# Three float16 products for the first bank of stage 1 in three of eight groups

**Profiler page.** How to read it: one execution, slowest core, us unless ns; L and a number is a source line. 1 busy time by engine, 2 the same in 40 slices (tenths; PEclk the granted TensorE clock), 3 DMA queues, 4 the chain that set the end, 5 groups by cost and what they waited for, 6 DMA issues and landing times.

```text
span 1670.5 us, 52042 instructions
## 1 busy us (share of the span) xinstructions
PE 1639.4 (98%) x20610; PEld 1631.1 (98%) x20610; DVE 1433.8 (86%) x2644; ACT 1252.9 (75%) x2114; POOL 1263.6 (76%) x1549
## 2 busy tenths in 40 slices
PE   6899999999999999999999999999999999999998
PEld 5899999999999999999999999999999999999998
DVE  6898888888888888888888888888888888888874
ACT  4577777777777777777777777777777777777775
POOL 4677777777777777777777777777777777777775
PEclk8999999999999999999999999999999999999999
DMA  9999999999999999999999999999999999999966
GB/s 282 355 344 338 329 335 334 330 330 328 333 334 332 329 330 329 342 329 327 332 330 331 329 329 331 336 332 326 332 335 330 328 330 329 336 332 330 334 176 177
DMA packets 667072, 540.29 MB, mean 323 GB/s; under 512 B 8272, under 2 KB 536784, under 8 KB 666832
## 3 DMA queue, kind: packets, MB, share of 16 engines
q10 hardware_dynamic: 528416, 268.45, 55.3%
q1 hardware_dynamic: 138416, 268.52, 49.3%
HBM read 268.50 MB, written 268.44 MB: 321 GB/s over the span
## 4 chain that ended last, share of the span: by engine, by line
PE 96%; DVE 2%; DMA 0%; issue 0%; ACT 0%; POOL 0%; SPq 0%; DVEq 0%; POOLq 0%; ACTq 0%
PE t_ps L453 55%; PE y_ps L467 13%; PE y_ps L469 13%; PE y_ps L470 13%; DVE part_stats L222 1%; DVE x_ring L302 1%; DMA x_ring<-x_dram 0%; ACT th L351 0%; PE chain_ps L480 0%; ACT t_sb L351 0%; POOL tl L402 0%; SPq L200 0%; DVE chain_ps L237 0%; POOL first_rest L425 0%; POOL bf_parts L429 0%
## 5 line engine op out<-in xcount | busy, mean ns | idle before, releaser
L402 POOL TENSOR_TENSOR tl<-t_sb,th 128x1024 f16<-128x1024 f32 x512 | 1093.9, 2137 | 350.5 <-ACT t_sb L351 188.8
L453 PE MATMUL t_ps<-dct,x_ring 128*128 128x128 f32 x8192 | 1030.6, 279 | 10.8 <-DMA x_ring<-x_dram 5.8
L351 ACT ACTIVATE th<-t_ps,inverse 128x512 f16<-128x512 f32 x1024 | 704.8, 688 | 374.0 <-PE t_ps L453 363.4
L453 PEld LDWEIGHTS t_ps<-dct,x_ring 128*128 128x128 f32 x8192 | 959.2, 193 | 11.6 <-ACT t_sb L351 5.8
L302 DVE SCALAR_TENSOR_TENSOR x_ring<-y_ps,undo,x_ring 128x1024 f32<-128x1024 f32 x513 | 656.7, 1280 | 183.5 <-PE y_ps L470 183.3
L467 PE MATMUL y_ps<-dh,th 128*128 128x128 f16 x4096 | 713.0, 219 | 2.4 <-POOL tl L402 1.4
L470 PE MATMUL y_ps<-dh,tl 128*128 128x128 f16 x4096 | 713.3, 219 | 0.0
L469 PE MATMUL y_ps<-dl,th 128*128 128x128 f16 x4096 | 713.2, 219 | 0.0
L351 ACT ACTIVATE t_sb<-t_ps,inverse 128x512 f32<-128x512 f32 x1024 | 706.0, 689 | 0.0
L222 DVE BATCH_NORM_STATS2 part_stats<-x_ring 128x6 f32<-128x512 f32 x1024 | 652.5, 680 | 4.0 <-DMA x_ring<-x_dram 4.0
L467 PEld LDWEIGHTS y_ps<-dh,th 128*128 128x128 f16 x4096 | 401.7, 98 | 4.7 <-issue 1.7
(11 more groups left out here) (25 smaller groups left out, 206.9 us busy)
## 6 DMA issues: line engine op xcount, KB each, us to landing
out_dram<-x_ring ACTq DMA_DIRECT2D x255, 1024.0 KB, 9.7
x_ring<-x_dram SPq DMA_DIRECT2D x254, 0.5 KB, 9.7
x_ring<-x_dram SPq DMA_DIRECT2D x4, 512.0 KB, 6.4
out_dram<-x_ring ACTq DMA_DIRECT2D x1, 512.0 KB, 5.7
out_dram<-x_ring ACTq DMA_DIRECT2D x2, 256.0 KB, 5.0
dct<-dct_dram SPq DMA_DIRECT2D x1, 64.0 KB, 1.9
```

The source lines that it names most:

```text
L351: last = nc.scalar.activation(into, t, ACT.Identity, scale=inverse[:, b, 1, i:i + 1])
L402: nc.gpsimd.tensor_tensor(tl[:, g % SPLIT_RING, :], t_sb[:, g % T_RING, :], th[:, g % SPLIT_RING, :], ALU.subtract).then_inc(tl_done, 1)
L453: last = nc.tensor.matmul(t_ps[n % T_BANKS][:, i % (BANK // P) * P:(i % (BANK // P) + 1) * P], x_ring[:, s, i * P:(i + 1) * P], dct[:, :], ...
```

**Old kernel.**

| what | value |
|---|---|
| median of 3 runs | 1673.47 us |
| the profiled execution's own time | 1672.27 us |
| its span | 1670.5 us |
| mean granted TensorE clock | 0.995 |
| TensorE (PE) busy | 1639.4 us, 98% |
| VectorE (DVE) busy | 1433.8 us, 86% |
| GpSimd (POOL) busy | 1263.6 us, 76% |
| ScalarE (ACT) busy | 1252.9 us, 75% |
| DMA, read and written | 540.29 MB, mean 323 GB/s |
| chain that ended last | PE 96%, of it stage 1 (L453) 55%, stage 2 13% + 13% + 13% |

**Task.**

```python
x = normal(16, 256, 128, 128) float32         # B, C, H, W
def _gn(v, G=32, eps=1e-5):                   # groups of 8 channels
    g = v.reshape(B, G, C // G, H, W)
    m, s = g.mean(axis=(2, 3, 4)), g.var(axis=(2, 3, 4))
    return ((g - m) / sqrt(s + eps)).reshape(v.shape)
y   = einsum('bchw,vw->bchv', _gn(x), Wx)     # 128-point DCT along w
out = einsum('bchv,kh->bckv', y, Wy)          # 128-point DCT along h
return x + out
```

**Modification.** In places 3, 5 and 7 of each batch from the fifth on (61 batches, 183 groups, here called halved), the first bank of stage 1, four of the group's eight images, no longer multiplies float32 x by the float32 matrix. Three steps ahead, ScalarE writes x times the group's scale as float16 (`xh`, 128x512), and VectorE writes x times the scale minus `xh` as float16 (`xl`, 128x512) in one operation, placed between the residual and the statistics. TensorE then runs three float16 matmuls for each of these images with `dh` and `dl`, and ScalarE's two copies of that bank use the constant 1/64 as scale. `xh` and `xl` have two places each; both writers wait until the group that last used the place has finished its first bank.

```diff
@@ -42,6 +42,8 @@
 T_BANKS = 3
 SPLIT_RING = 3
 STAGE2_LAG = 2
+X_RING_HALVES = 2
+X_SPLIT_LAG = 3
 RESIDUAL_LAG = 2
 T_GAIN = 64.0
 D_GAIN = 64.0
@@ -62,6 +64,8 @@
 CHAIN_AHEAD = 7
 STATS_AHEAD = CHAIN_AHEAD + BATCH
 SINGLE_LOADS = 4
+HALVED_PLACES = (3, 5, 7)
+FIRST_HALVED_BATCH = 4
 CHAIN = 17
 BF_PARTS = 3
 SPLIT = 4
@@ -112,6 +116,8 @@
         t_sb = sbuf("t_sb", [P, T_RING, COLS], F32)
         th = sbuf("th", [P, SPLIT_RING, COLS], F16)
         tl = sbuf("tl", [P, SPLIT_RING, COLS], F16)
+        xh = sbuf("xh", [P, X_RING_HALVES, BANK], F16)
+        xl = sbuf("xl", [P, X_RING_HALVES, BANK], F16)
         dct = sbuf("dct", [P, P], F32)
         dh = sbuf("dh", [P, P], F16)
         dl = sbuf("dl", [P, P], F16)
@@ -149,6 +155,9 @@
         waits_passed = sem("waits_passed")
         root_done = sem("root_done")
 
+        xh_done = sem("xh_done")
+        xl_done = sem("xl_done")
+
         t_done = sem("t_done")
         t_copied = sem("t_copied")
         tl_done = sem("tl_done")
@@ -181,6 +190,20 @@
 
         def chain_first(m):
             return FIRST_CHAINS[m] if m < len(FIRST_CHAINS) else starts[m] - CHAIN_AHEAD
+
+        def halved(g):
+            m, _, i = place_in_batch(g)
+            return m >= FIRST_HALVED_BATCH and i in HALVED_PLACES
+
+        halved_groups = [g for g in range(groups) if halved(g)]
+        halved_number = {g: k for k, g in enumerate(halved_groups)}
+
+        def x_split_at(g):
+            return g + X_SPLIT_LAG if g + X_SPLIT_LAG in halved_number else None
+
+        def last_user(g):
+            k = halved_number[g]
+            return halved_groups[k - X_RING_HALVES] if k >= X_RING_HALVES else None
 
         chain_starting = {chain_first(m): m for m in range(len(FIRST_CHAINS), len(sizes))}
 
@@ -285,6 +308,15 @@
                                                           in1=mean[:, 0:n], op0=ALU.mult, op1=ALU.mult)
                 last.then_inc(chain_done, 1)
 
+            def low_of_x(g):
+                (_, b, i), k = place_in_batch(g), halved_number[g] % X_RING_HALVES
+                dve.wait_ge(xh_done, halved_number[g] + 1)
+                if last_user(g) is not None:
+                    dve.wait_ge(t_done, 2 * last_user(g) + 1)
+                nc.vector.scalar_tensor_tensor(out=xl[:, k, :], in0=x_ring[:, slot(g), 0:BANK],
+                                               scalar=inverse[:, b, 1, i:i + 1], in1=xh[:, k, :],
+                                               op0=ALU.mult, op1=ALU.subtract).then_inc(xl_done, 1)
+
             def residual(g):
                 m, _, i = place_in_batch(g)
                 if i == 0:
@@ -317,6 +349,8 @@
                 chain_at(g, 0)
                 if inside(g - RESIDUAL_LAG):
                     residual(g - RESIDUAL_LAG)
+                if x_split_at(g) is not None:
+                    low_of_x(x_split_at(g))
                 chain_at(g, 1)
                 for ahead in range(*FIRST_STATS.get(g, (g + STATS_AHEAD, g + STATS_AHEAD + 1))):
                     if inside(ahead):
@@ -347,10 +381,19 @@
                     halves = [th[:, g % SPLIT_RING, cols], t_sb[:, g % T_RING, cols]]
                     t = t_ps[n % T_BANKS][:, :]
                     act.wait_ge(t_done, n + 1)
+                    gain = 1.0 / D_GAIN if bank == 0 and halved(g) else inverse[:, b, 1, i:i + 1]
                     for into in halves:
-                        last = nc.scalar.activation(into, t, ACT.Identity,
-                                                    scale=inverse[:, b, 1, i:i + 1])
+                        last = nc.scalar.activation(into, t, ACT.Identity, scale=gain)
                     last.then_inc(t_copied, 1)
+
+            def high_of_x(g):
+                (m, b, i), k = place_in_batch(g), halved_number[g] % X_RING_HALVES
+                act.wait_ge(chain_done, m * CHAIN + 12)
+                if last_user(g) is not None:
+                    act.wait_ge(t_done, 2 * last_user(g) + 1)
+                    act.wait_ge(xl_done, halved_number[g] + 1 - X_RING_HALVES)
+                nc.scalar.activation(xh[:, k, :], x_ring[:, slot(g), 0:BANK], ACT.Identity,
+                                     scale=inverse[:, b, 1, i:i + 1]).then_inc(xh_done, 1)
 
             def store(g):
                 s = slot(g) // PAIR
@@ -385,6 +428,8 @@
                 if m is not None:
                     take_root(m)
                 copy_t(g)
+                if x_split_at(g) is not None:
+                    high_of_x(x_split_at(g))
             store(groups - PAIR - 1)
             store_part(groups - 2, 0, IMAGES)
             store_part(groups - 1, 0, IMAGES // 2)
@@ -445,14 +490,24 @@
             def stage1(g):
                 s = slot(g)
                 pe.wait_ge(*arrival(g))
+                if halved(g):
+                    pe.wait_ge(xl_done, halved_number[g] + 1)
                 for i in range(IMAGES):
                     n = 2 * g + i // (BANK // P)
                     first = i % (BANK // P) == 0
                     if first and n >= T_BANKS:
                         pe.wait_ge(t_copied, n - T_BANKS + 1)
-                    last = nc.tensor.matmul(t_ps[n % T_BANKS][:, i % (BANK // P) * P:(i % (BANK // P) + 1) * P],
-                                            x_ring[:, s, i * P:(i + 1) * P], dct[:, :],
-                                            start=first, stop=True, skip_group_check=True)
+                    cols = slice(i % (BANK // P) * P, (i % (BANK // P) + 1) * P)
+                    into = t_ps[n % T_BANKS][:, cols]
+                    if halved(g) and i < BANK // P:
+                        k = halved_number[g] % X_RING_HALVES
+                        nc.tensor.matmul(into, xh[:, k, cols], dh[:, :], start=first, stop=False, skip_group_check=True)
+                        nc.tensor.matmul(into, xh[:, k, cols], dl[:, :], start=False, stop=False, skip_group_check=True)
+                        last = nc.tensor.matmul(into, xl[:, k, cols], dh[:, :], start=False, stop=True,
+                                                skip_group_check=True)
+                    else:
+                        last = nc.tensor.matmul(into, x_ring[:, s, i * P:(i + 1) * P], dct[:, :],
+                                                start=first, stop=True, skip_group_check=True)
                     if (i + 1) % (BANK // P) == 0:
                         last.then_inc(t_done, 1)
 
```

**Predicted.** TensorE was taken to bound the kernel, with VectorE level with it after the change. A gain of 45.8 us less 2 for a brush with VectorE gave 1630 us, between 1625 and 1643; faster by over 0.2% given 0.93.

**Effect.** Change in run time: -2.4%.

| what | before | after |
|---|---|---|
| median | 1673.44 us (1672.32 to 1674.09, 4 runs) | 1632.33 us (1631.16 to 1633.55, 4 runs) |
| ratio | | 0.9756, 95% interval 0.9742 to 0.977 |
| span of the profiled execution | 1670.5 us | 1631.8 us |
| mean granted TensorE clock | 0.995 | 0.998 |

A forecast was written before the change was run, and what follows sets the result against it.

The forecast's parts named there:

- TensorE sets the pace: Steady state: TensorE is busy every microsecond from 800 to 1000 us; a group takes 3.18 us of it.
- 45.8 us for the products: Stage 1 on TensorE: four images in each of 183 groups change price, 732 x 0.0625 = 45.8 us saved.
- An image so costs 0.230 us in float32: Stage 1 on TensorE: one image costs 0.230 us in float32, against 0.1675 us as three float16 products.
- for a brush with VectorE: 2 us taken off the 45.8 us gain, for VectorE having almost no room left beside TensorE.
- VectorE level with TensorE: VectorE's batch of 8 groups: 22.8 us plus three new operations, 24.6 to 24.7 us, against TensorE's 24.69.
- ScalarE and the transfers: ScalarE has room for three writes of about 0.69 us a batch; transfers rise from 329 to about 340 GB/s.
- The forecast's way to a slower end: VectorE's new operation takes the whole residual's time: 26.6 us a batch, about 1745 us; slower given 0.04.

**Why the forecast held, and which of its terms was off.**

**TensorE sets the pace: right, and it still does.** After the change TensorE is busy in 799.97 of 800 us in mid-run, and the profile shows no wait of it there. The measured gain, 41.1 us, is the shorter work of TensorE, and no other cost or gain shows beside it: with the float16 products alone, and neither ScalarE nor VectorE writing their operands, the kernel took 1631.83 us against 1632.33 with all of the change; with the two writers alone and stage 1 left in float32 it took 1673.12 us, the time before the change.

**45.8 us for the products: the mechanism right, the term too large by 4.6 us.** The step that was off is "An image so costs 0.230 us in float32", which divided the 1.84 us of a whole stage 1 by its 8 images. That time holds a part that is paid once for each float32 run, an unbroken string of float32 records on TensorE: the first record, behind float16 products, takes 0.165 us until the next one starts, where every later one takes 0.112. In a halved group (one of the 183 whose first four images go as float16 products) the 8 float32 records that are left take 0.945 us, more than half of 1.84; the four images taken out give back 0.895 us, not 0.92. The float16 side was priced right: 12 products take 0.67 us, 4 x 0.1675. So a halved group saves 0.225 us, not 0.25, and 183 of them save 41.2 us. That each float32 run has this price was shown by making more of them: with float16 and float32 images taking turns in halved groups, three more float32 runs in each, a lone float32 image took 0.28 us instead of 0.224, and the time rose by 28.9 us to 1661.18.

**2 us taken off "for a brush with VectorE": no such cost shows.** Taking VectorE's and ScalarE's new work away moved the time by half a microsecond, within the spread. The forecast of 1630 us came within 2.3 us of 1632.33 in part by luck: a gain 4.6 us too large and a cost of 2 us that didn't come partly cancelled.

**VectorE level with TensorE: right, though its operation was sized too short.** The forecast gave it 0.60 to 0.65 us, and its record lasts 952 ns in the mean. Where it doesn't start while GpSimd's long subtraction `tl` runs (57 of 183), the record lasts 743 ns and the next operation starts about 0.66 us after its start: that is its own occupation, close to the forecast. The other 126 last 1047 ns in the mean, about 0.3 us of it waiting for GpSimd. Without the operation VectorE waits for 2.03 us in a batch of 8 groups; three times 0.66 us nearly fill that. The added waiting did no harm that shows, because it takes up room and no more. Its size follows the room: a batch is 24.83 us long after the change and the operation lasts 920 ns in mid-run; with float16 and float32 images taking turns a batch is 25.30 us and the operation 1072 ns; with the two writers alone 25.49 us and 1136 ns. Against the change as it is, the batch grows by 0.47 and 0.66 us, three operations by 0.46 and 0.65. (Batch lengths are the distance between VectorE's reciprocals, one a batch, over 47 to 49 batches.)

**ScalarE and the transfers: right.** The forecast gave ScalarE's new operation 0.69 us and had the transfers follow. The operation takes 737 ns, and the profile shows no wait of TensorE for ScalarE from 400 to 1200 us. The transfers went from 329 to 340 GB/s in the stretch from 800 to 1000 us.

**The forecast's way to a slower end** was that VectorE's operation takes as long as the whole residual, 1.28 us, and costs 1.2 us a batch. With the writers alone the operation did come near that, 1164 ns over the run, and the kernel took 1673.12 us: a length that holds waiting, here about 0.42 us of it (1164 against 743 ns), can't be added up as work. What a VectorE operation of more than 0.66 us of own work would cost was not tried.

**What to carry to other kernels.**

Price work that is taken out by the difference between two strings of it of different length in the trace, not by a mean over one: what is paid once a string, here 0.05 us at the first float32 record behind float16 products, stays and is paid whole. Keep products of one type together on TensorE: taking turns cost this kernel 28.9 us. An engine that shows no idle time isn't yet the limit: look whether the engine ahead of it is dense too, and whether some operation has become longer than its shortest instance: that excess can be waiting inside the record, as it was here.

**What the runs showed of the hardware.**

**Going over from float16 to float32 costs TensorE about 0.05 us, the way back nothing that shows.** Inside an unbroken run of float32 records a float32 image of 128x128 takes 0.224 us, two records of 0.112; alone between float16 products it takes 0.28 us. The chain of waits shows at which end the difference stands. The last three records of such a run, after the change:

```profile
781.93 0.34 PE t_ps L509 x3
782.27 0.06 PE y_ps L522
```

and the first five of a run, with float16 and float32 images taking turns in halved groups:

```profile
715.35 0.06 PE y_ps L525
715.40 0.61 PE t_ps L509 x5
```

Three last records take 0.34 us, 0.112 each. Five first ones take 0.61 us, where five of 0.112 would take 0.56. Start to start, in the median from 400 to 1200 us, the first record behind a float16 product takes 0.165 us, every later one 0.112, the last ahead of a float16 product too, and float16 products keep 0.056 us beside either kind. Why the first one takes longer, no experiment shows.

**A VectorE operation with two operands in SBUF and a GpSimd operation hold each other up.** After the change, timeline of VectorE, 800 to 827 us (start us, us, engine, line):

```profile
813.61 1.19 DVE L316 SCALAR_TENSOR_TENSOR xl<-x_ring,inverse,xh 128x512 f16<-128x512 f32 x1
814.72 1.27 DVE L245 BATCH_NORM_STATS2 part_stats<-x_ring 128x6 f32<-128x512 f32 x2
...
820.52 0.74 DVE L316 SCALAR_TENSOR_TENSOR xl<-x_ring,inverse,xh 128x512 f16<-128x512 f32 x1
```

and of GpSimd in the same stretch:

```profile
812.12 2.13 POOL L447 TENSOR_TENSOR tl<-t_sb,th 128x1024 f16<-128x1024 f32 x1 [0.77 <-ACT t_sb L386]
814.21 0.65 POOL L456 TENSOR_TENSOR x_ring<-x_ring,dc_shift 1x8 f32<-1x8 f32 x1
...
817.86 0.20 POOL L456 TENSOR_TENSOR x_ring<-x_ring,dc_shift 1x8 f32<-1x8 f32 x1
...
820.49 0.18 POOL L468 CAST bf_parts<-sum_of_spreads 128x8 bf16<-128x8 f32 x1
820.75 0.58 POOL L470 TENSOR_TENSOR first_rest<-sum_of_spreads,bf_parts 128x8 f32<-128x8 f32 x1
```

At 813.61 VectorE's operation meets GpSimd's `tl`, which runs to 814.25, and lasts 1.19 us: it ends at 814.80, 0.55 us after `tl`. GpSimd's next addition, of eight elements, then takes 0.65 us instead of 0.20: it ends 0.06 us after VectorE's operation. Over the run, 126 of the 183 operations start while `tl` runs; all but one of them end 0.54 to 0.55 us after it. At 820.52 VectorE meets only short GpSimd operations, takes 0.74 us, and holds up the GpSimd operation behind the cast to 0.58 us. The residual, with one operand in PSUM, runs across `tl` unhindered, at 1.27 us. The Trainium skill, "SBUF — State Buffer", section "SBUF: two separate sides", states that a VectorE operation with two SBUF inputs and a GpSimd operation that reads SBUF exclude each other for the whole instruction; the trace agrees: the 126 operations that start while `tl` runs last 1047 ns in the mean, and in a run in which the operation took one operand from PSUM and stood ahead of the residual, all 183 started while `tl` ran and lasted 745 ns in the mean. Such a wait stands inside the record of the operation, and the profile lists it under no idle time.
